# Fetching the first attention operands inside the projection, with plain products added on TensorE

### Which function is being tuned?

```python
xn = layernorm(x)                                   # (1, 4096, 256)
Q, K, V = heads(xn @ W_Q), heads(xn @ W_K), heads(xn @ W_V)
probs = softmax(Q @ K.T / 4 + causal)
attn = (probs @ V) @ W_o
scores = softmax(xn @ gate_w.T).T                   # router, 16 experts
topk_weight, topk_idx = top_k(scores, 512)          # each expert picks 512 tokens
experts = scatter_add(topk_idx, topk_weight * ffn(xn[topk_idx]))
out = x + attn + experts + shared_ffn(xn)
```

### Which lines change?

The fetches of keys, values and queries move into a new class `Front`, whose buffers for the first head group and the first two query tiles live through both blocks. The projection's sync queue now fetches the keys, values and queries of tiles 0 and 1, and the ones of the first key buffer, behind the stores of groups 4 and 5. The projection no longer ends with the waits on its stores; the attention's sync, ScalarE and GpSimd streams make them (`stored`, `tables`) before they read. The router's softmax stands ahead of the last group's low parts on VectorE, and its exponential ahead of that group's high parts on ScalarE. TensorE ends the projection with 10 products of the identity with itself; each first-pass product of tiles 0 and 1 gets two such products in front, and of tile 2 one, into the bank that the real product then overwrites.

```diff
+    def ahead(self, eng, n):
+        eng.wait_ge(self.s_pst[n], 64 + 64)
+        eng.wait_ge(self.s_vst[n], 16 + 16)
+        self.queries(eng, self.QT[n], self.s_q[n], 0, n)
+        self.keys(eng, self.KT, self.V, self.s_kv[n], 0, n)
+
+    def stored(self, eng):
+        for s in range(2):
+            eng.wait_ge(self.s_pst[s], 64 * (NG // 2) + 64)
+            eng.wait_ge(self.s_vst[s], 16 * (NG // 2) + 16)
...
 # project, sync
                 for n in range(NG - 4, NG):
                     group(n // 2, n % 2, n + 3 < NG, n + 2 < NG)
+                    if n == NG - 4:
+                        eng.wait_ge(s_shd, 16 * len(shared) + 16)
+                        front.ones(eng, front.KT)
+                    if n < NG - 2:
+                        front.ahead(eng, n - (NG - 4))
                 k.soft.sync(eng)
-                eng.wait_ge(k.soft.s_dq, 16)
-                for s in range(2):
-                    eng.wait_ge(s_tab[s], 16 * (NG // 2))
-                    eng.wait_ge(s_xst[s], 16 * (NG // 2) + 16)
-                    eng.wait_ge(s_pst[s], 64 * (NG // 2) + 64)
-                    eng.wait_ge(s_vst[s], 16 * (NG // 2) + 16)
...
 # project, vector
                 for s in range(2):
                     values(NG // 2 - 1, s)
+                    if s == 1:
+                        eng.wait_ge(s_vev, 4 * NG + 2)
+                        k.soft.vector(eng)
                     rest(NG // 2 - 1, s)
-                eng.wait_ge(s_vev, 4 * NG + 2)
-                k.soft.vector(eng)
...
 # project, scalar
                 for s in range(2):
+                    if s == 1:
+                        k.soft.scalar(eng)
                     group(NG // 2 - 1, s, s == 0, False)
-                k.soft.scalar(eng)
...
 # project, tensor
                 for s in range(2):
                     group(NG // 2 - 1, s, s == 0)
+                for n in range(10):
+                    eng.matmul(pT[0][:, 0:P], k.identf[:, :], k.identf[:, :], start=True, stop=True)
...
 # attend
+        DENSE = {0: 2, 1: 2, 2: 1}
...
-        HEAD = [u[1] for u in FIRST if u[0] == "max"]
+        HEAD = len([u for u in FIRST if u[0] == "max"])
...
 # attend, sync
-                for n in range(SLOTS):
+                front.stored(eng)
+                front.tables(eng)
+                for n in range(HEAD, SLOTS):
                     fetch_q(n)
-                    if n == 1:
-                        for p in range(2):
-                            for i in range(2):
-                                eng.dma_start(KT[p][i * HALF + KR:i * HALF + KM, :, :].bitcast(F32),
-                                              k.ones[:, None, :].to_broadcast([2, 2, T])).then_inc(s_one, 16)
-                    if n >= SLOTS - len(HEAD):
-                        store_max(n - SLOTS + len(HEAD))
+                    if n < 2 * HEAD:
+                        store_max(n - HEAD)
+                    if n == 2 * HEAD:
+                        front.ones(eng, KT[1])
...
 # attend, scalar
-                for n in range(NQ):
+                front.stored(eng)
+                for n in range(HEAD, NQ):
                     fetch_kv(eng, 0, n)
...
 # attend, tensor, unit
                     tile = slice(i * HALF, i * HALF + KR)
+                    for _ in range(DENSE.get(t, 0)):
+                        eng.matmul(ps[:, 0:P], k.identf[:, :], k.identf[:, :], start=True, stop=True)
```

More of the change, by code:

```diff
@@ L131, in _, with __init__, keys, queries @@
                                           fill=fill, base=ch * n * HALF, channel_multiplier=ch).then_inc(s, 1)
-def project(nc, k, x, wq, wk, wv, gate, shared):
+class Front:
+    KV = 16 * 5
+    def __init__(self, k):
+        self.k = k
+        self.KT = k.sb("a_k0", [HALF + KM, 2, T], F32R)
+        self.QT = [k.sb(f"a_q{n}", [HALF + KM, 2, GT], F32R) for n in range(2)]
+        self.V = k.sb("a_v0", [P, NT, HG * VD + VW - VD])
+        self.s_kv = [k.sem(f"a_kv0{n}") for n in range(NG)]
+        self.s_q = [k.sem(f"a_sq{n}") for n in range(2)]
+        self.s_one, self.s_pad = k.sem("a_one"), k.sem("a_pad")
+        self.s_tab, self.s_xst, self.s_vst, self.s_pst = (
+            [k.sem(f"p_{n}{s}") for s in range(2)] for n in ("tab", "xst", "vst", "pst"))
+    def keys(self, eng, KT, V, sem, g, n):
+        k = self.k
+        kv = k.kd.rearrange("(a i d) t n -> i d t a n", i=2, d=DH)
+        vv = k.vd.rearrange("(b p) w -> p b w", p=P)
+        for i in range(2):
+            row, heads, cols = i * HALF, slice(2 * g, 2 * g + 2), slice(n * GT, (n + 1) * GT)
+            eng.dma_start(KT[row:row + 2 * DH, :, cols].bitcast(F32),
+                          kv[i, :, :, heads, cols].rearrange("d t a n -> (d t) a n")).then_inc(sem, 16)
+            eng.dma_start(KT[row + 2 * DH:row + KR, :, cols].bitcast(F32),
+                          kv[i, :, HIGH, heads, cols]).then_inc(sem, 16)
+        eng.dma_start(V[:, n * TG:(n + 1) * TG, 0:HG * VD],
+                      vv[:, n * TG:(n + 1) * TG, g * HG * VD:(g + 1) * HG * VD]).then_inc(sem, 16)
+    def queries(self, eng, QT, sem, g, j):
+        qv = self.k.qd.rearrange("(a i d) t n -> i d t a n", i=2, d=DH)
+        for i in range(2):
+            row = i * HALF
+            for rows, part in ((slice(row, row + 2 * DH, 2), HIGH), (slice(row + 1, row + 2 * DH, 2), HIGH),
+                               (slice(row + 2 * DH, row + KR), LOW)):
+                eng.dma_start(QT[rows, :, :].bitcast(F32),
+                              qv[i, :, part, 2 * g:2 * g + 2, j * GT:(j + 1) * GT]).then_inc(sem, 16)
+    def ones(self, eng, KT):
+        for i in range(2):
+            eng.dma_start(KT[i * HALF + KR:i * HALF + KM, :, :].bitcast(F32),
+                          self.k.ones[:, None, :].to_broadcast([2, 2, T])).then_inc(self.s_one, 16)
+    def ahead(self, eng, n):
[7 more added lines that the diff above has]
+            eng.wait_ge(self.s_vst[s], 16 * (NG // 2) + 16)
+    def tables(self, eng):
+        eng.wait_ge(self.k.soft.s_dq, 16)
+        for s in range(2):
+            eng.wait_ge(self.s_tab[s], 16 * (NG // 2))
+            eng.wait_ge(self.s_xst[s], 16 * (NG // 2) + 16)
@@ L136, in project @@
+def project(nc, k, x, wq, wk, wv, gate, shared, front):
     ctx = ExitStack()
@@ L159, in project @@
         s_ve, s_sd, s_xn, s_dve = (c.sem(f"p_{n}") for n in ("ve", "sd", "xn_", "dve"))
-        s_tab = [c.sem(f"p_tab{s}") for s in range(2)]
+        s_tab, s_xst, s_vst, s_pst = front.s_tab, front.s_xst, front.s_vst, front.s_pst
         s_tr, s_xs, s_qk, s_v, s_vev = (c.sem(f"p_{n}") for n in ("tr", "xs", "qk", "v", "vev"))
-        s_xst = [c.sem(f"p_xst{s}") for s in range(2)]
         s_hi, s_lo = (c.sem(f"p_{n}") for n in ("hi", "lo"))
-        s_vst = [c.sem(f"p_vst{s}") for s in range(2)]
-        s_pst = [c.sem(f"p_pst{s}") for s in range(2)]
-        s_vp = c.sem("p_vp")
         xg = x.rearrange("a (g k p) d -> (a g) p k d", k=TG, p=P)
@@ L213, in _ @@
                     group(n // 2, n % 2, n + 3 < NG, n + 2 < NG)
-                k.soft.sync(eng)
-                eng.wait_ge(k.soft.s_dq, 16)
-                for s in range(2):
-                    eng.wait_ge(s_tab[s], 16 * (NG // 2))
-                    eng.wait_ge(s_xst[s], 16 * (NG // 2) + 16)
-                    eng.wait_ge(s_pst[s], 64 * (NG // 2) + 64)
-                    eng.wait_ge(s_vst[s], 16 * (NG // 2) + 16)
+                    if n == NG - 4:
[3 more added lines that the diff above has]
+                        front.ahead(eng, n - (NG - 4))
+                k.soft.sync(eng)
             @block.gpsimd
             def _(eng):
+                eng.memset(front.V[:, :, HG * VD:], 0.0).then_inc(front.s_pad, 1)
                 eng.dma_start(k.ones.rearrange("r (p n) -> (r p) n", n=P), k.onesf[0:2 * T // P, :]).then_inc(s_shd, 16)
@@ L562, in finish_sync, with attend @@
         eng.wait_ge(self.s_dq, 16)
-def attend(nc, k, shared):
+def attend(nc, k, shared, front):
     ctx = ExitStack()
@@ L579, in attend @@
     with ctx:
-        KT = [c.sb(f"a_k{n}", [HALF + KM, 2, T], F32R) for n in range(2)]
-        QT = [c.sb(f"a_q{n}", [HALF + KM, 2, GT], F32R) for n in range(SLOTS)]
-        V = [c.sb(f"a_v{n}", [P, NKB, HG * VD + VW - VD]) for n in range(2)]
+        KT = [front.KT, c.sb("a_k1", [HALF + KM, 2, T], F32R)]
+        QT = [*front.QT, *[c.sb(f"a_q{n}", [HALF + KM, 2, GT], F32R) for n in range(2, SLOTS)]]
+        V = [front.V, c.sb("a_v1", [P, NKB, HG * VD + VW - VD])]
         PR = [c.sb(f"a_p{n}", [P, HG, GT]) for n in range(PBUF)]
@@ L592, in attend @@
         pO = c.bank("a_po")
-        s_kv = [[c.sem(f"a_kv{p}{n}") for n in range(NQ)] for p in range(2)]
-        s_q = [c.sem(f"a_sq{n}") for n in range(SLOTS)]
+        s_kv = [front.s_kv, [c.sem(f"a_kv1{n}") for n in range(NQ)]]
+        s_q = [*front.s_q, *[c.sem(f"a_sq{n}") for n in range(2, SLOTS)]]
         s_nq = [c.sem(f"a_nq{n}") for n in range(SLOTS)]
```

(21 more changed lines are left out.)

### Where does the old version spend its time?

How to read it: one execution, slowest core, us unless ns; L and a number is a source line. 1 busy time by engine, 2 the same in 40 slices (tenths; PEclk the granted TensorE clock), 3 DMA queues, 4 the chain that set the end, 5 groups by cost and what they waited for, 6 DMA issues and landing times. The chain is left out here.

```text
span 2494.7 us, 53128 instructions
## 1 busy us (share of the span) xinstructions
PE 2362.8 (95%) x20318; PEld 1530.6 (61%) x20318; DVE 1955.5 (78%) x3719; ACT 1503.4 (60%) x2907; POOL 229.3 (9%) x201
## 2 busy tenths in 40 slices
PE   7869999999999999999999999997798999999997
PEld 4445555555555555554555555555787888888886
DVE  6669999999999888999999999834744666666664
ACT  2215667787777777787777777762223554544543
POOL 1011000000000000000000000001111233232332
PEclk9959999999999999999999999968899999999998
DMA  8892000003000004000000000002233444444434
GB/s 285 304 187 57 16 10 10 6 6 79 10 11 10 11 19 104 19 10 10 11 2 10 4 4 4 4 6 89 68 119 120 128 119 100 129 131 132 129 93 126
DMA packets 143171, 167.93 MB, mean 67 GB/s; under 512 B 54552, under 2 KB 108312, under 8 KB 142888
## 3 DMA queue, kind: packets, MB, share of 16 engines
q1 hardware_dynamic: 123864, 140.61, 18.1%
q0 software_dynamic: 12832, 20.29, 4.6%
q10 hardware_dynamic: 6272, 4.26, 1.0%
HBM read 117.86 MB, written 48.56 MB: 67 GB/s over the span
## 5 line engine op out<-in xcount | busy, mean ns | idle before, releaser
L959 ACT ACTIVATE a_p<-a_ps 128x512 f32<-128x512 f32 (+2 forms) x2176 | 1122.9, 590 | 440.9 <-PE a_ps L1054 277.8
L866 DVE TENSOR_REDUCE a_mp<-a_pm 128x1 f32<-128x512 f32 (+3 forms) x2176 | 1293.1, 662 | 95.7 <-PE a_pm L1003 49.7
L991 PE MATMUL a_pm<-a_k,a_q 48*128 48x512 f32 (+3 forms) x2304 | 839.5, 449 | 32.4 <-DMA a_v<-v_padded 19.8
L1054 PE MATMUL a_ps<-a_q,a_k 50*128 50x512 f32 (+3 forms) x2304 | 770.3, 431 | 6.7 <-DMA a_q<-a_nb 5.8
L1076 PE MATMUL a_po<-a_p,a_v 128*32 128x384 f32 (+2 forms) x8736 | 615.4, 386 | 0.0
L1054 PEld LDWEIGHTS a_ps<-a_q,a_k 50*128 50x128 f32 x2304 | 379.6, 189 | 379.0 <-ACT a_p L959 307.5
L991 PEld LDWEIGHTS a_pm<-a_k,a_q 48*128 48x128 f32 x2304 | 389.2, 190 | 88.0 <-DVE a_mp L866 55.1
L1076 PEld LDWEIGHTS a_po<-a_p,a_v 128*32 128x32 f32 x8736 | 204.7, 110 | 201.5 <-issue 123.4
L1482 DVE TENSOR_TENSOR e_hf<-e_g,e_pu 128x512 f32<-128x512 f32 x128 | 88.1, 688 | 172.0 <-ACT e_g L1437 172.0
L1437 ACT ACTIVATE e_g<-e_pg 128x512 f32<-128x512 f32 x128 | 76.5, 598 | 242.7 <-PE e_pu L1515 242.7
L1525 PE MATMUL e_po<-e_wdp,e_hp 128*128 128x256 f32 x1536 | 203.3, 285 | 0.0
(11 more groups left out here) (151 smaller groups left out, 1674.6 us busy)
## 6 DMA issues: line engine op xcount, KB each, us to landing
e_wgu<-in_wg SPq DMA_DIRECT2D x18, 1024.0 KB, 5.4
e_wgu<-in_wu SPq DMA_DIRECT2D x18, 1024.0 KB, 7.6
e_wd<-in_wd SPq DMA_DIRECT2D x18, 1024.0 KB, 10.1
a_q<-q_parts SPq DMA_DIRECT2D x192, 64.0 KB, 2.4
q_parts<-p_parts SPq DMA_DIRECT2D x16, 512.0 KB, 4.2
k_parts<-p_parts SPq DMA_DIRECT2D x16, 512.0 KB, 5.0
a_k<-k_parts SPq DMA_DIRECT2D x48, 128.0 KB, 3.3
v_padded<-p_v SPq DMA_DIRECT2D x8, 544.0 KB, 5.2
```

What stands on the lines that cost most here:

```text
L866: eng.tensor_reduce(mp[:, i, heads[0]:heads[-1] + 1, r, kc], ps[:, 0:len(heads) * w].rearrange("p (a n) -> p a n", n=w), AX.X, ALU.max).th ...
L959: eng.activation(pr[:, i, heads[0]:heads[-1] + 1, off:GT], pS[n % HEADS][:, 0:len(heads) * w].rearrange("p (a n) -> p a n", n=w), ACT.Exp) ...
L991: last = eng.matmul(ps[:, n * w:(n + 1) * w], QT[t % SLOTS][tile, a, r * P:(r + 1) * P], KT[g % 2][tile, a, kc * GT:kc * GT + w], start=n ...
L1054: last = eng.matmul(ps[:, m * w:(m + 1) * w], KT[TILES[t][0] % 2][tile, a, b * P:(b + 1) * P], QT[t % SLOTS][tile, a, off:GT], start=m == ...
```

### How long did it take before?

| | |
|---|---|
| median of 3 runs | 2512.21 us (2511.89 to 2525.94) |
| the profiled execution's own time | 2496.44 us |
| its span in the profile | 2494.7 us |
| TensorE matmul busy | 2362.8 us (95%) |
| VectorE busy | 1955.5 us (78%) |
| ScalarE busy | 1503.4 us (60%) |
| mean granted TensorE clock | 0.964 |

### What was predicted before the run?

The prediction took the order of events, not throughput, as the limit around the change. The stream starting near 163 us instead of 166, plus another 3 us from the clock, sums to 6 us, to 2506 us, range 2488 to 2524.

### Faster or slower?

New time over old: 1.0466, so slower.

| | before | after |
|---|---|---|
| median | 2519.08 us (10 runs, 2482.97 to 2552.68) | 2624.7 us (10 runs, 2591.45 to 2648.67) |
| ratio | | 1.0466, 95% interval 1.0397 to 1.0536 |
| the profiled execution's own time | 2496.44 us | 2662.21 us |
| its span in the profile | 2494.7 us | 2660.5 us |
| TensorE matmul busy | 2362.8 us (95%) | 2537.6 us (95%) |

The change made the kernel 4.7% slower. The ratio compares undisturbed executions alone, and the profiled execution after was a disturbed one, 37.5 us above the median.

The account below looks back on a forecast made before the run.

Parts of the forecast that it names:

- The attention's first product 14 us earlier: Handover from projection to attention: without waits for stores and first fetches, the block ends near 120 us, first product 14 us earlier.
- The products bring TensorE to about VectorE's pace, and the first pass takes 30 us: Attention's first pass: two plain products per unit, about 0.22 us each at full clock; 30 us allowed, ending near 150.
- the forecast's own rival: First pass: clock falls in the handover, each plain product costs 0.44 us; about 2524 us (slower by over 1%: 0.09).
- A higher clock does not shorten the first pass: Attention's first pass: VectorE held it even at half clock, 8.00 of 8 us busy, so its 26 us stay.
- The stream waits for the ones of the second key buffer: Ahead of the stream: ones queue behind tile 2's maxima and a query fetch; start near 163 us instead of 166.
- A gain of 3 us from the clock: After the handover: new idle time can drop the clock again, so only another 3 us is counted from it.
- The other side: Handover and first pass: clock falls, pass 40 us or more, stream near 173; about 2524 us (slower by over 1%: 0.09).

### Why was the prediction wrong?

The forecast was 2506 us, 6 us below the 2512 known then; the measured median is 2624.7, 4.7% slower than before. The main cause is the 124 plain float32 products put in front of the products for the row maxima of tiles 0 to 2. Added alone to the kernel before, they cost 92 us by the medians (2629.48 against 2537.63 us; 3.2%, interval 1.8% to 4.5%). In the trace that is 58 us in the first pass (tiles 0 and 1, ahead of the stream) and 50 in tile 2's. Taken out of the changed kernel, they leave it at 2516.46 us, 1.5% faster than the kernel before beside it (interval 0.35% to 2.6%). Whether the earlier handover gains anything by itself is open: with none of the products in the passes, 40 of them instead of 10 at the projection's end and the ones of the second key buffer fetched early, the kernel took 2513.49 us against 2513.82 (interval 0.9% faster to 0.5% slower).

- **The attention's first product 14 us earlier: nearly right.** It came 11.6 us earlier, at 122.94 us. The projection ended later than the forecast 120 us: the sync queue was still issuing the last stores and the router's table (until 122.16 us), with the DMA share at 1.00 to 1.07.
- **The products bring TensorE to about VectorE's pace, and the first pass takes 30 us: the step that failed.** It took 83.9 us, against 26.0 before. Two terms were mis-sized. First the price: 0.22 us a product was taken from the full clock, but at half clock, at which all of this pass ran, two products took 1.15 us, 0.58 each, dearer also than the 0.44 of the forecast's own rival. Second, what was behind them, which the forecast put at nothing: before, products of 48 partitions on the two halves in turn start 0.46 us apart; with products of 128 partitions between them, one such product with its mask (a unit) takes 0.97 us until the next can start. Together 2.12 us a unit stand against the 0.69 us that VectorE needs. Even at full clock the pass would not have kept VectorE's pace. With 40 products instead of 10 at the projection's end TensorE ran the pass's first 2.7 us at a granted clock of 1.00: there the first unit of 256 columns took it 1.22 us with its two float32 products, and VectorE 0.43. With each product replaced by one bf16 product of 512 columns, tile 0 took 14.7 us at 1.00, against 7.7 without products.
- **A higher clock does not shorten the first pass: right.** Without products it took 26.0 us at half clock throughout and 25.1 us when TensorE entered it at full clock and kept that for some 5 us. VectorE sets it, so there was little there for plain products to win.
- **The stream waits for the ones of the second key buffer: right.** The wait was 15.04 us, against some 13 us in the forecast (from 150 to 163). With those ones fetched early it was gone, and tile 2's maxima were ready 15.0 us sooner. The trace gives the wait no more of the loss than that.
- **A gain of 3 us from the clock: wrong in sign.** The clock fell at about 118.3 us and rose at 388, against 116.9 and 192 before. Tile 2's pass, with a plain product per unit at half clock, took 104.8 us instead of 39.5, only 15.0 of them the wait for the ones, and in the profiled execution the two tiles behind it lost another 27 us at half clock. That last part does not come from the products: the same two tiles lost 24 and 23 us in the two kernels with the new handover and no products in the passes, and 2 us with the products alone added to the kernel before. It goes with a clock that came back later under the new handover; why it did is open.
- **The other side: half right, far too small.** It said that the clock falls in the handover between the blocks and the pass takes 40 us or more, for 2524 us. The clock did fall there, but that was not decisive: when TensorE entered the pass at 1.00, behind 40 products, the clock fell within 3 us under the plain products, the pass took 81.8 us, and the kernel stayed 3.2% slower than before.

The Trainium skill's page "TensorE: Matmul & The Clock Gate" says in its Part 1 ("What's actually happening") that the default state is throttled "and activity releases the throttle". The trace differs if activity is read as the busy share of the records: TensorE was busy 20.00 of 20 us at 0.50, window after window. The measurement decides: from 225 to 388 us TensorE was busy without gaps and the clock did not rise. The same page of the Trainium skill, in "Weight-path perf modes", says that float32 weights get no fast load. The trace fits that without showing that it is the reason: at half clock the load of the float32 identity had a median of 333 ns, that of the 128 bf16 columns of the wide products 106 ns.

What stays open is when the clock rises. In the profiles it came back near 192 us in the kernel before, near 270 without products in the passes, near 313 with the products alone and at 388 in the changed kernel, in each case out of a stretch in which TensorE was busy without gaps. With 40 products at the projection's end and none in the passes it came back near 183 us, fell near 197 in a wait of 6.8 us, and came back again near 251. That the float32 products hold it down is not shown, since it also stayed down where there were none; that they do not keep it up is.

### What carries over to other kernels?

Price a filler product at the clock that the stretch really has, and add what it does to its neighbours: here 0.58 us a product instead of 0.22, and 0.97 us a unit instead of the 0.46 us at which units on alternate halves of the partitions had started. Ask first which engine sets the stretch: a pass that VectorE holds to 26.0 us at half clock, and to 25.1 us entered at full clock, has little to win from a higher clock and much to lose from work on TensorE. And when fetches are moved forward, look for the one whose counter a later wait sums up: the ones of a buffer not needed for a long time cost 15 us because the stream waited for all of them.

### What did the runs show of the hardware that was not expected?

The granted clock fell from 1.00 to 0.50 while TensorE was busy. With float32 identity products in the pass it fell at about 126.7 us, 2.7 us into the pass and without idle time there; the 0.60 us of idle time ahead of the pass cannot alone be the reason, since with wide bf16 products in their place the clock outlasted the same 0.60 us by 16 us. There it fell at about 140.6 us, 2 us behind a wait of 1.09 us; whether that wait brought it down is not shown. It also stayed at 0.50 through long stretches without a gap, from 225 to 388 us in the changed kernel. Also unexpected was the cost of a 128-partition product between products of 48 partitions: at half clock, start distances of 0.46 us became 2.12 us for a unit, of which only 1.15 are the two plain products themselves. That the lost overlap of the two halves is the reason is read from the starts and was not tested by itself.
